# Scores from two slope terms in four column groups, one-op rounding of queries and values, and the normalisation on GpSimd

**Trace summary.** The page is one execution under the profiler, slowest core; times in us unless marked ns, Lnnn a source line. Parts: engine busy times, 40 slices in busy tenths (PEclk is TensorE's granted clock), DMA queues, the critical chain, the costliest instruction groups (busy, mean ns, idle before and its releaser), DMA issues. The chain is left out here.

```text
span 713.0 us, 12471 instructions
## 1 busy us (share of the span) xinstructions
PE 637.2 (89%) x3662; PEld 531.5 (75%) x3662; DVE 546.5 (77%) x1437; ACT 499.0 (70%) x1021; POOL 238.7 (33%) x223
## 2 busy tenths in 40 slices
PE   7997949998869987989989999999966999989994
PEld 6883449888858876767768999987755777759894
DVE  4985868999846674778787888877766989847896
ACT  3886747878756657777787776766545999934666
POOL 5024224334404452443443333333235666300000
PEclk9998979999989998999999999999995999999998
DMA  5630011111000000000000000000000000000122
GB/s 149 172 88 29 0 31 50 40 45 44 1 1 1 0 1 0 1 0 0 0 1 0 1 1 1 1 0 1 1 0 1 3 5 4 11 12 28 48 75 89
DMA packets 32633, 16.73 MB, mean 23 GB/s; under 512 B 1949, under 2 KB 32585, under 8 KB 32585
## 3 DMA queue, kind: packets, MB, share of 16 engines
q1 hardware_dynamic: 31528, 15.63, 7.5%
q10 hardware_dynamic: 1056, 0.52, 0.2%
HBM read 11.69 MB, written 4.46 MB: 23 GB/s over the span
## 5 line engine op out<-in xcount | busy, mean ns | idle before, releaser
L1202 ACT ACTIVATE G<-pG,lstm_b 128x512 f32<-128x512 f32 (+1 forms) x252 | 155.8, 635 | 67.4 <-PE pG L1191 56.6
L1191 PE MATMUL pG<-H_hi,WT_hi 128*128 128x512 f32 (+2 forms) x252 | 96.5, 383 | 14.9 <-POOL H_lo L1263 9.1
L1191 PE MATMUL pG<-H_hi,WT_lo 128*128 128x512 f32 (+2 forms) x252 | 95.5, 379 | 0.0
L1191 PE MATMUL pG<-H_lo,WT_hi 128*128 128x512 f32 (+2 forms) x252 | 95.3, 378 | 0.0
L1263 POOL TENSOR_TENSOR H_lo<-G,H_hi 128x512 f32 (+2 forms) x36 | 49.5, 1376 | 91.7 <-DVE H_hi L1232 91.7
L1266 POOL TENSOR_TENSOR S_lo<-G,S_hi 128x512 fp32r<-128x512 f32 (+1 forms) x36 | 45.5, 1263 | 80.2 <-DVE S_hi L1234 80.2
L1191 PEld LDWEIGHTS pG<-H_hi,WT_hi 128*128 128x128 f32 x252 | 48.4, 192 | 25.9 <-issue 13.1
L1229 DVE TENSOR_TENSOR G<-G 128x512 f32<-128x512 f32 (+1 forms) x72 | 45.1, 626 | 20.0 <-ACT G L1208 18.2
L131 DVE BATCH_NORM_STATS2 n_st<-z 128x6 f32<-128x128 f32 x256 | 55.8, 281 | 2.2
L1191 PEld LDWEIGHTS pG<-H_hi,WT_lo 128*128 128x128 f32 x252 | 48.3, 192 | 8.6
L1191 PEld LDWEIGHTS pG<-H_lo,WT_hi 128*128 128x128 f32 x252 | 48.5, 192 | 7.7
(11 more groups left out here) (234 smaller groups left out, 1681.2 us busy)
## 6 DMA issues: line engine op xcount, KB each, us to landing
xs_c<-in_x_dram SPq DMA_DIRECT2D x16, 256.0 KB, 2.8
out_dram<-os_ SPq DMA_DIRECT2D x16, 256.0 KB, 2.3
xs_a<-in_x_dram SPq DMA_DIRECT2D x14, 256.0 KB, 3.1
Wn<-in_L_gnn_Wih_dram SPq DMA_DIRECT2D x4, 256.0 KB, 3.9
Wn<-in_L_gnn_Whh_dram SPq DMA_DIRECT2D x3, 256.0 KB, 2.9
xs_a<-in_x_dram ACTq DMA_DIRECT2D x2, 256.0 KB, 3.8
score_rows<-sT SPq DMA_DIRECT2D x16, 16.0 KB, 1.4
eT<-score_rows SPq DMA_DIRECT2D x2, 128.0 KB, 2.1
```

The lines of the kernel that those rows point to most:

```text
L1191: ins = pe.matmul(cols(pG[ts.slot][g], ts), w, h, start=(i == 0), stop=(i == len(parts) - 1))
L1202: act.activation(cols(G[:, ts.slot, g, :], ts), cols(pG[ts.slot][g], ts), ACT.Tanh if g == G_ else ACT.Sigmoid, bias=lstm_b[:, 4 * ts.pi + ...
```

**Timings so far.**

| | before |
|---|---|
| median of 3 runs | 716.09 us |
| profiled execution, its own time | 714.72 us |
| its span in the trace | 713.0 us |
| TensorE (PE) busy | 637.2 us, 89% of the span |
| VectorE (DVE) busy | 546.5 us, 77% |
| ScalarE (ACT) busy | 499.0 us, 70% |
| GpSimd (POOL) busy | 238.7 us, 33% |

**Reference program.**

```python
x = _layernorm(x + _L0_gnn_ref(x, adj, ...), axis=-1)
x = _layernorm(x + _L1_gnn_ref(x, L1_gnn_W, adj, L1_gnn_bias), axis=-1)
x = _layernorm(x + _L2_gnn_ref(x, adj, ...), axis=-1)      # LSTMs over windows of nodes
x = _layernorm(x + _L3_gnn_ref(x, ...), axis=-1)           # attention over 256 edges, 4 heads
```

```python
Xq = (H @ W_lin.T).reshape(bt, n, h, dh)
Xv = (H @ W_val.T).reshape(bt, n, h, dh)
Qs = Xq[:, src]
Kt = Xq[:, dst]
e = jnp.einsum('behd,hd->beh', jax.nn.leaky_relu(Qs + Kt, 0.2), a)
e = e + jnp.log(A0[src, dst] + EPS)[None, :, None]
# softmax over the edges of each source node, then
Y = jax.ops.segment_sum(attn[..., None] * Vt, src, num_segments=n)   # Vt = Xv[:, dst]
```

**Modification.** The rounded queries (four batches in each of two slots) and the rounded values (64 homes, in the place of the LSTM output) become one tensor each for the high and the low part. One op then writes queries and values of two batches: `two_places` is an access pattern that steps from a query's slot to the value's home. GpSimd normalises, with four scaled ops per tile, and writes straight into the residual `XS`; the copy of the normalised tile into `XS` goes. The leaky slope was a product by 0.2 on ScalarE and a maximum on VectorE, 512 columns at a time. Now ScalarE makes two terms of it, 0.2 x and relu(0.8 x), each 1024 columns wide, and TensorE multiplies both by the head vectors and adds them in PSUM. The scores of the four batches of a tile stand in four groups of 32 partitions, each from its own 32 columns of TensorE, so that four small stores per tile replace one. All turns of the stage are written out. Tensors of the preparation are moved into a scope that ends early.

```diff
-            H_hi = l2.sb("H_hi", [P, GROUPS, P, GB], F32R)
-            H_lo = l2.sb("H_lo", [P, GROUPS, P, GB], F32R)
+            T_hi = l2.sb("T_hi", [P, QS + NB, P], F32R)
+            T_lo = l2.sb("T_lo", [P, QS + NB, P], F32R)
+            V_hi, V_lo = (T[:, QS:QS + NB, :] for T in (T_hi, T_lo))
...
+                x3T_hi, x3T_lo = (W[:, 0:2 * TC].rearrange("p (s b d) -> p s b d", s=2, b=TB) for W in (W_hi, W_lo))
+                L_lin = sc.sb("L_lin", [P, 2, 2 * TC])
+                L_pos = sc.sb("L_pos", [P, 2, 2 * TC])
...
-                pE = [sc.ps(f"pE{i}") for i in range(2)]
+                pE = sc.ps("pE", [P, 2 * TC])
...
+                def two_places(T, t, s, q):
+
+                    slot, home = TB * s + 2 * q, QS + TB * t + 2 * q
+                    return bass.AP(T, slot * P, [[(QS + NB) * P, P], [P, 2], [(home - slot) * P, 2], [1, P]])
...
-                        def keep(t, s, j, at):
-                            pool.wait_ge(x3_done, TB * t + TB)
-                            pool.tensor_copy(XS[:, ds(t * TB, TB), :], x3[:, s, :, :]).then_inc(kept, 1)
-
-                        def v_low(t, s, j, at):
-                            pool.wait_ge(qv_copied, 2 * t + 2)
-                            pool.wait_ge(hs_done, GT * at[0] + GT)
-                            tl = ds(t * TB, TB)
-                            pool.tensor_tensor(V_lo[:, tl, :], V[:, s, :, :], V_hi[:, tl, :].bitcast(F32), ALU.subtract).then_inc(v_lo, 1)
-                        pipeline(pool, NT, [(0, whole), (4, v_low), (2, keep)])
+                        def apply2(t, s, j, at):
+
+                            pool.wait_ge(n2.sh_done, t + 1)
+                            for b in range(TB):
+                                pool.tensor_scalar(XS[:, TB * t + b, :], z2[:, s, b, :], n2.rs[:, s, b:b + 1], n2.sh[:, s, b:b + 1],
+                                                   ALU.mult, ALU.add).then_inc(x3_done, 1)
+                        pipeline(pool, NT, [(0, whole), (1, apply2)], straight=NT)
...
                         def score(t, s, j, at):
...
-                            for q in range(2):
-                                pe.wait_ge(l_done, 2 * t + q + 1)
-                                for b in (0, 1):
-                                    u = 2 * q + b
-                                    ins = pe.matmul(pS[0:BH, 0:NE], a_heads[:, u, :], L[:, s, q, NE * b:NE * b + NE], start=(u == 0), stop=(u == TB - 1))
+                            pe.wait_ge(lin_done, t + 1)
+                            pe.wait_ge(pos_done, t + 1)
+                            for b in range(TB):
+                                for i, L in enumerate((L_lin, L_pos)):
+                                    ins = pe.matmul(pS[HR * b:HR * b + HR, 0:NE], a_heads[:, :], L[:, s, NE * b:NE * b + NE],
+                                                    start=(i == 0), stop=(i == 1), tile_position=(0, HR * b))
                             ins.then_inc(s_ps, 1)
...
-                                act.copy(Q_hi[:, s, 2 * q:2 * q + 2, :], both[:, :, 0, :])
-                                act.copy(V[:, s, 2 * q:2 * q + 2, :], both[:, :, 1, :])
-                                act.copy(V_hi[:, ds(t * TB + 2 * q, 2), :], both[:, :, 1, :]).then_inc(qv_copied, 1)
-
-                        def scale(t, s, j, at):
-                            for q in range(2):
-                                act.wait_ge(e_ps, 2 * t + q + 1)
-                                if late(t):
-                                    act.wait_ge(s_ps, t - 1)
-                                act.mul(L[:, s, q, :], pE[q][:, :], SLOPE).then_inc(zs_done, 1)
+                                act.copy(two_places(T_hi, t, s, q), by_half(pQV[q])).then_inc(qv_hi, 1)
+
+                        def leaky(t, s, j, at):
+
+                            if late(t):
+                                act.wait_ge(s_ps, t - 1)
+                            act.wait_ge(e_ps, t + 1)
+                            act.mul(L_lin[:, s, :], pE[:, :], SLOPE).then_inc(lin_done, 1)
+                            act.activation(L_pos[:, s, :], pE[:, :], ACT.Relu, scale=1.0 - SLOPE).then_inc(pos_done, 1)
...
-                        pipeline(act, NT, [(4, scale), (1, root), (2, copy_x), (3, high), (1, apply2), (5, copy_s), (5, at_tiles({15: lambda: soft.exp(act)}))])
+                        pipeline(act, NT, [(1, root), (4, leaky), (2, copy_x), (3, high), (5, copy_s), (5, at_tiles({15: lambda: soft.exp(act)}))], straight=NT)
...
-                                dve.tensor_tensor(Q_lo[:, s, 2 * q:2 * q + 2, :], both[:, :, 0, :], Q_hi[:, s, 2 * q:2 * q + 2, :].bitcast(F32), ALU.subtract).then_inc(q_lo, 1)
-
-                        def leaky(t, s, j, at):
-                            for q in range(2):
-                                dve.wait_ge(zs_done, 2 * t + q + 1)
-                                dve.tensor_tensor(L[:, s, q, :], pE[q][:, :], L[:, s, q, :], ALU.max).then_inc(l_done, 1)
-                        pipeline(dve, NT, [(1, stats2), (4, leaky), (1, shift2), (2, x_low), (3, low),
+                                dve.tensor_tensor(two_places(T_lo, t, s, q), by_half(pQV[q]), two_places(T_hi, t, s, q).bitcast(F32), ALU.subtract).then_inc(qv_lo, 1)
+
+                        pipeline(dve, NT, [(1, stats2), (2, x_low), (1, shift2), (3, low),
...
-                            sp.dma_start(score_rows[ds(t, 1), :, :].rearrange("o r e -> (o r) e"), sT[:, s, :]).then_inc(s_out[s], 16)
+                            for b in range(TB):
+                                sp.dma_start(score_rows[ds(t, 1), HEADS * b:HEADS * b + HEADS, :].rearrange("o r e -> (o r) e"),
+                                             sT[HR * b:HR * b + HEADS, s, :]).then_inc(s_out[s], 16)
```

More of the change, by code:

```diff
@@ L21 @@
 HD = P // HEADS
+HR = 32
 BH = TB * HEADS
@@ L27 @@
 GT = GB // TB
+QS = 2 * TB
 EPS = 1e-5
@@ L51, in pipeline @@
         step(t)
[L52 to L56, removed]
+    if peel < n:
+        with eng.Fori(peel // STEPS, n // STEPS) as turn:
+            for u in range(STEPS):
+                for d, stage in stages:
+                    stage(STEPS * turn + (u - d), (u - d) % 2, STEPS // 2 * turn + (u - d) // 2,
+                          (STEPS // GT * turn + (u - d) // GT, (u - d) % GT))
     for t in range(n, n + depth):
@@ L290, in adj_resnorm_kernel @@
         WoT = sb("WoT", [P, P])
-        a_heads = sb("a_heads", [P, TB, BH])
+        a_heads = sb("a_heads", [P, HR])
         srcdstT = sb("srcdstT", [P, NE], F32R)
@@ L301, in adj_resnorm_kernel @@
         WT_lo = sb("WT_lo", [P, 2 * SKIPS - 1, 4 * P], F32R)
-        picked_rows = sb("picked_rows", [P, EC, P])
         dst1h = sb("dst1h", [P, EC, P])
-        srcT = sb("srcT", [P, NE])
-        A_sb = sb("A_sb", [P, P])
-        iota_row = sb("iota_row", [P, NE])
         iota_col = sb("iota_col", [P, EC])
-        srow = sb("srow", [P, 2, NE])
         scol = sb("scol", [P, EC, 2])
@@ L316, in adj_resnorm_kernel @@
         zero_scope.__enter__()
+        srow = zero_scope.sb("srow", [P, 2, NE])
+        iota_row = zero_scope.sb("iota_row", [P, NE])
+        A_sb = zero_scope.sb("A_sb", [P, P])
+        srcT = zero_scope.sb("srcT", [P, NE])
+        picked_rows = zero_scope.sb("picked_rows", [P, EC, P])
         splitT = zero_scope.sb("splitT", [P, 3, P])
@@ L415, in _ @@
                     dve.memset(log_eps[:, :], LOG_EPS)
-                    dve.memset(a_heads[:, :, :], 0.0).then_inc(ones_ok, 1)
+                    dve.memset(a_heads[:, :], 0.0).then_inc(ones_ok, 1)
                     dve.memset(ones[:, :], 1.0).then_inc(ones_ok, 1)
@@ L663, in vectors @@
                         dve.tensor_tensor(lstm_b[:, :], vec[:, V_BIH:V_BHH], vec[:, V_BHH:V_ALL], ALU.add)
[L664 to L667, removed]
+                        for h in range(HEADS):
+                            rows = slice(HD * h, HD * h + HD)
+                            dve.tensor_copy(a_heads[rows, h:h + 1], vec[rows, V_A:V_A + 1])
                     def low(t, s, j, at):
@@ L917, in adj_resnorm_kernel @@
         with Scope(nc) as l2:
-            H_hi = l2.sb("H_hi", [P, GROUPS, P, GB], F32R)
-            H_lo = l2.sb("H_lo", [P, GROUPS, P, GB], F32R)
+            T_hi = l2.sb("T_hi", [P, QS + NB, P], F32R)
+            T_lo = l2.sb("T_lo", [P, QS + NB, P], F32R)
+            V_hi, V_lo = (T[:, QS:QS + NB, :] for T in (T_hi, T_lo))
+            H_hi, H_lo = (V.rearrange("p b d -> p (b d)").rearrange("p (g t b) -> p g t b", g=GROUPS, b=GB) for V in (V_hi, V_lo))
             with Scope(nc) as sc:
@@ L1271, in adj_resnorm_kernel @@
             l3.__enter__()
-            V_hi, V_lo = (H[:, :, :, :].rearrange("p g t b -> p (g t b)").rearrange("p (b d) -> p b d", d=P) for H in (H_hi, H_lo))
             att = l3.sb("att", [P, EC, NB * HEADS])
             soft_buf = SoftmaxBuffers(l3)
-            sT = l3.sb("sT", [BH, 2, NE])
+            sT = l3.sb("sT", [P, 2, NE])
```

(95 more changed lines are left out.)

**Predicted.** TensorE was taken to bound the score stage at 5.22 - 1.90 + 1.25 = 4.57 us a tile: 10.4 us less over 16 tiles, about 1 us given back by GpSimd's normalisation, so -9 us, 707 us; range 699 to 738 us.

**Effect.** The edit cost 2.7% of the run time.

The changed kernel takes 734.52 us (median of 4 runs, 733.55 to 737.73) against 715.33 us for the kernel before on the same chip. The ratio is 1.0271, 95% interval 1.0236 to 1.0306: slower by 19 us. The profiled execution took 733.55 us, with a span of 731.8 us against 713.0 before.

What follows compares the result with a forecast made beforehand.

Steps and rivals of the forecast that it cites:

- TensorE and ScalarE both full in the score stage: Score stage before the change, 580 to 600 us: TensorE busy 20.00 of 20 us, ScalarE 19.49.
- The works of the engines: Score stage, work per tile after the change: ScalarE about 4.0 us, VectorE about 3.7, GpSimd about 3.6.
- The scores in four column groups: TensorE's 16 score records a tile: groups side by side, about threefold, some 1.25 us instead of 3.8 without overlap.
- None of the three then sets the period; TensorE does: Score stage: not ScalarE, VectorE or GpSimd but TensorE sets the period, 4.57 us a tile, 0.65 us less.
- The strongest other side: TensorE's scores start strictly in program order, take 3.1 us a tile, kernel about 735 us; about four chances in ten.

**Why the prediction was wrong.**

The prediction was 707 us, faster; the kernel went from 715.33 to 734.52 us.

The main cause of the loss is a ring of waits between ScalarE and VectorE, into which the change put the two slope ops (0.2 x and relu(0.8 x)), 1.81 us a tile. ScalarE's list became root (the square root of the variance), slopes, casts (the rounding to high parts). The root waits for VectorE's statistics. VectorE waits for the first cast, that of the normalised tile, and then works without a gap through low parts, residual sum and statistics, for which the next root waits. One turn, from start to start in the trace, costs root 0.20, slopes 1.81, first cast 0.61, its low part 0.61, reciprocal and shift of the normalisation 0.28, low parts of queries and values 1.20, sum and statistics 2.04: 6.75 us, the measured period, against 5.22 before. The second cast, of queries and values, runs beside this and is not in the sum. Over the twelve full tiles the longer period is 18.4 us of the 18.8 us by which the profiled spans differ. With nothing but the slope ops moved behind the casts in ScalarE's list the kernel took 722.1 us; with one slope op and its score matmuls left out the period fell by that op's 0.90 us, to 5.86, and the kernel took 719.45 us.

The change also put reciprocal and shift behind the first low part in VectorE's list, where they had stood ahead of it. Ahead of it they would fall into VectorE's wait of 2.66 us; no run tests this, and 0.28 us in twelve tiles, 3.4 us, is an estimate of what it cost.

A second ring explains most of what is left when the slopes are moved. The slope ops read one PSUM tile of 1024 columns that the gather fills as a whole, so the next gather (1.03 us) waits for both ops and these wait for all of the gather. With the slopes moved and cut into halves with signals of their own, the period was 5.26 us and the kernel took 716.96 us, a ratio to the kernel before of 1.0018 (1.0003 to 1.0033). The hoped-for 4.57 us a tile were not reached in any run.

Step by step:

- TensorE and ScalarE both full in the score stage: right for the kernel before by its busy records (20.00 and 19.49 us of 20).
- The works of the engines: ScalarE was put at 4.0 us a tile and has 3.9 (11.44 us of 20, times 6.75); VectorE at 3.7 and has 4.0 (11.80 us of 20, times 6.75); GpSimd at 3.6 and has 3.0 (8.82 of 20). These were close.
- The scores in four column groups, expected to run side by side in about 1.25 us: right, and a little better. They take 1.09 us for 16 records, where 8 took 1.90. In the trace all eight records of the first slope term start before 594.48 us, when the first of the second term does, although each group's second term stands before the next group's first in the program.
The Trainium skill, "TensorE: Matmul & The Clock Gate", section "The mechanism", says that matmuls at different tile positions overlap.
By that, the trace agrees: 16 records in 1.09 us.
The Trainium skill says in the same section that the starts of matmuls keep program order.
By that, the trace does not agree, with the order of starts just told, and here the measurement decides; what put the records into that order is not shown.
- "None of the three then sets the period; TensorE does", with 4.57 us a tile: this is the step that failed. The period was taken as the largest sum of work on one engine. TensorE's sum itself was not far off: with the slopes moved and the granted clock at 1.00 it was busy 17.05 of 20 us, which at 5.62 us a tile is 4.79. But the largest sum is the period only while the waits leave one engine always busy. After the change no engine was: in 20 us TensorE was busy 15.37, ScalarE 11.44, VectorE 11.80. What set the period was the ring of 6.75 us through ScalarE and VectorE. The lists should have been followed from wait to wait through both engines, with the new place of the slopes.
- The strongest other side was put at 735 us, from score records that run one group after another. The number is that of the result and the reason is not: with half of the score matmuls left out the kernel took 734.16 us, the same. The forecast range, 699 to 738 us, reached up to the measured time for the sake of those slow scores; that it holds the result is luck.

TensorE's granted clock between 580 and 600 us was 1.00 before and is 0.87 after, a mean of stretches at 2.4 GHz and at 1.2 GHz. TensorE sat idle for 2.05 us ahead of the gather that starts at 597.76 us, and in that gather its records grew from 0.28 to 0.42 us; ahead of the gather of the tile before it sat idle for 0.53 us, and those records stayed short. The clock did not set the time: the turn from root to root was 6.76 us with the short records and 6.75 with the long ones, and none of the waits in the ring is for TensorE.

**What to carry to other kernels.**

A sum of work by engine is a lower bound of a pipeline's period, not a forecast of it: when a change moves a step to another engine or another place of a list, follow the waits around once (here root, slopes, first cast, low parts, statistics, root) and add up what stands between. Two engines that each wait 2 to 3 us for the other in every tile were the sign of such a ring in this trace. An op in the ring then costs its full length although its engine stands idle for part of every tile, and its place in the list decides whether it is in the ring; the test is to move it with everything else kept. Before two short ops with signals of their own are merged into a wide one, ask which producer and which consumer now wait for the whole.

**What the runs showed of the hardware.**

Score matmuls in four groups of 32 columns ran side by side although the matmuls of each group stand together in the program: 16 records in 1.09 us, where 8 records in one group took 1.90; one after the other, 16 would take an estimated 3.8. GpSimd's scaled op with two operands per partition took 448 ns for 128x128 in the score stage, less than the 606 ns of a compare with one operand per partition early in the kernel. A slope op of 1024 columns starts 0.90 us before the next one (593.62 to 594.52), and a record of one lasts 1.00 us; two ops of 512 columns took 1.06 us before from the first start to the last end, so making them wider saved little.
